# Rows of q and k ordered (d, part), softmax sums inverted once per batch, v loads and context stores on SyncE

## The diff under test

Four things change. (1) The loads of q and k give the 48 rows of a tile in the order (d, part) instead of (part, d), for both alike. (2) The sums of a batch are read back from DRAM during the attention as 128x64, inverted once and stored to a new DRAM tensor `inverse`; the last batch is done at the start of the next stage. (3) The next stages load that inverse (broadcast over 16 rows) where they loaded the sums, and their reciprocals of 128x512 go. (4) SyncE issues the v loads and context stores.

```diff
@@ HeadLoads.load
-                             rows.rearrange("s (d h) t -> s d (h t)", h=PER_TILE)).then_inc(self.s_loaded[r], 16)
+                             rows.rearrange("s (d h) t -> d s (h t)", h=PER_TILE)).then_inc(self.s_loaded[r], 16)
@@ module
+def sums_of(weighed, b):
+    return weighed[bass.ds(NG * b, NG), :, 1, 0].rearrange("g h (n t) -> (g h) n t", t=H * S // P)
@@ attention, SyncE
                 heads.load(sp, 0, 3)
+                heads.wait_stores(sp)
+                load_v(0, 0)
 
                 def step(i, r, turn):
...
                     if there(i, 1):
                         store_shifts(i + 1, (r + 1) % RING)
                         if not is_first(i):
-                            pool.wait_ge(s_pv, i)
+                            sp.wait_ge(s_pv, i)
                         load_v(turn + (r + 1) // RING, (r + 1) % RING)
                     if not is_first(i):
                         store_weighed(i - 1, r + 1)
@@ attention, GpSimd
+            @block.gpsimd
+            def _(pool):
+                def step(i, r, turn):
+                    if ends_batch(i, r, 1):
+                        for s in s_weighed:
+                            pool.wait_ge(s, 16 * 2 * turn)
+                        if not (isinstance(turn, int) and turn == 1):
+                            pool.wait_ge(s_inverse_out, 16 * (turn - 1))
+                        pool.dma_start(sums[:, :], sums_of(sh.weighed, turn - 1)).then_inc(s_sums, 16)
+                    if ends_batch(i, r, 3):
+                        pool.wait_ge(s_inverse, turn)
+                        pool.dma_start(sh.inverse[turn - 1], sums[:, :]).then_inc(s_inverse_out, 16)
+                each_group(pool, step, *BY_BATCH)
@@ attention, VectorE
                     if far:
-                        maxima(i + 2, r + 2, range(2, UNITS))
-                each_group(dve, step)
+                        maxima(i + 2, r + 2, range(2, UNITS // 2))
+                    if ends_batch(i, r, 2):
+                        wait_apart(dve, s_sums, 16 * turn)
+                        dve.reciprocal(sums[:, :], sums[:, :]).then_inc(s_inverse, 1)
+                    if far:
+                        maxima(i + 2, r + 2, range(UNITS // 2, UNITS))
+                each_group(dve, step, *BY_BATCH)
@@ Context
-            for n, dst in enumerate((self.ratio[p][k], self.sums[p][k])):
-                sp.dma_start(dst[:, :], groups[:, :, n].rearrange("g h c t -> (g h) c t")).then_inc(self.s_in[p], 16)
-
-    def invert(self, dve, b, p, half):
-        dve.wait_ge(self.s_in[p], 16 * 2 * KT * (half + 1))
+            sp.dma_start(self.ratio[p][k][:, :], groups[:, :, 0].rearrange("g h c t -> (g h) c t")).then_inc(self.s_in[p], 16)
+            rows = self.sh.inverse[b].rearrange("(h n) t -> h (n t)", h=H)[k * (H // KT):(k + 1) * (H // KT), :]
+            sp.dma_start(self.inverse[p][k][:, :], rows.unsqueeze(1).broadcast_to([H // KT, HD, S])).then_inc(self.s_in[p], 16)
+
+    def load_last_sums(self, sp):
+        sp.dma_start(self.sums[:, :], sums_of(self.sh.weighed, B - 1)).then_inc(self.s_sums, 16)
+
+    def invert_last(self, dve):
+        dve.wait_ge(self.s_sums, 16)
+        dve.reciprocal(self.sums[:, :], self.sums[:, :]).then_inc(self.s_inverse, 1)
+
+    def store_last(self, sp):
+        sp.wait_ge(self.s_inverse, 1)
+        sp.dma_start(self.sh.inverse[B - 1], self.sums[:, :]).then_inc(self.s_stored, 16)
+        sp.wait_ge(self.s_stored, 16)
+
+    def multiply(self, pool, b, p, half):
+        pool.wait_ge(self.s_in[p], 16 * 2 * KT * (half + 1))
         for k in range(KT):
-            dve.reciprocal(self.sums[p][k][:, :], self.sums[p][k][:, :]).then_inc(self.s_recip, 1)
...
```

More of the change, by code:

```diff
@@ L95, in __init__ @@
         self.weighed = nc.dram_tensor("weighed", [GROUPS, GH, 2, HD, S], F32, kind="Internal").ap()
+        self.inverse = nc.dram_tensor("inverse", [B, P, H * S // P], F32, kind="Internal").ap()
         self.v_ones = nc.dram_tensor("v_ones", [B, P, TT, H * 32], F32, kind="Internal").ap()
@@ L449 @@
 UNITS = TILES * KINDS
+RING = NG
 WEIGH_AT = {2: (0,), 5: (1, 3), 8: (2,)}
 TURN_AT = 3
+BY_BATCH = (RING + 2, 5)
 READY = {0: 6, 1: 8, 3: 8, 2: 10}
@@ L454 @@
 EARLIER = ((1, slice(0, P), slice(0, P)), (0, slice(0, TILE), slice(TILE, P)))
-RING = NG
 def bank_of(u):
@@ L570, in attention, with each_group, ends_batch @@
         s_weighed = [sem(f"weighed{i}") for i in two]
+        s_sums, s_inverse, s_inverse_out = sem("sums"), sem("inverse"), sem("inverse_out")
         weighed = [(s, 16 * (GROUPS // 2)) for s in s_weighed]
-        def each_group(eng, step, head=2):
+        sums = sb("sums", [P, H * S // P])
+        def each_group(eng, step, head=2, turns=(GROUPS - RING) // RING):
             for i in range(head):
                 step(i, i % RING, i // RING)
-            with eng.Fori(0, (GROUPS - RING) // RING) as t:
+            with eng.Fori(0, turns) as t:
                 for n in range(head, head + RING):
                     step(RING * t + n, n % RING, t + n // RING)
-            for i in range(GROUPS - RING + head, GROUPS):
+            for i in range(RING * turns + head, GROUPS):
                 step(i, i % RING, i // RING)
+        def ends_batch(i, r, after):
+            return r == after and not (isinstance(i, int) and i < RING)
         def there(i, n):
@@ L595, in store_shifts, with load_v, store_weighed @@
                                  shift_rows[r % 2][:, :].bitcast(F32)).then_inc(s_shifted[r], 16)
+                def load_v(b, r):
+                    sp.dma_start(v[r][:, :, :], v_ones[b, :, :, GH * 32 * r:GH * 32 * (r + 1)]).then_inc(s_v[r], 16)
+                def store_weighed(i, r):
+                    sp.wait_ge(s_raw, i + 2)
+                    sp.dma_start(sh.weighed[i].rearrange("h n c t -> (h n c) t"),
+                                   raw[r % 2][:, :]).then_inc(s_weighed[r % 2], 16)
                 heads.load(sp, 0, 2)
@@ L630, in step @@
                         store_weighed(i - 1, r + 1)
-                each_group(pool, step)
+                each_group(sp, step, head=1)
                 store_weighed(GROUPS - 1, GROUPS - 1)
-                for s, value in weighed:
+            @block.gpsimd
[11 more added lines that the diff above has]
+                each_group(pool, step, *BY_BATCH)
+                for s, value in weighed + [(s_inverse_out, 16 * (B - 1))]:
                     pool.wait_ge(s, value)
@@ L825, in __init__ @@
         self.sh, self.weighed, self.hi, self.lo = sh, weighed, hi, lo
-        self.sums = [[sb(f"sums{p}{k}") for k in range(KT)] for p in range(2)]
+        self.sums = ctx.enter_context(nc.sbuf_tensor(f"{name}_sums", [P, H * S // P], F32))
+        self.inverse = [[sb(f"inverse{p}{k}") for k in range(KT)] for p in range(2)]
         self.ratio = [[sb(f"ratio{p}{k}") for k in range(KT)] for p in range(2)]
         self.s_in = [sem(f"in{p}") for p in range(2)]
-        self.s_recip, self.s_ratio, self.s_hi, self.s_lo = sem("recip"), sem("ratio"), sem("hi"), sem("lo")
+        self.s_ratio, self.s_hi, self.s_lo = sem("ratio"), sem("hi"), sem("lo")
+        self.s_sums, self.s_inverse, self.s_stored = sem("sums"), sem("inverse"), sem("stored")
     def wait_stores(self, sp):
@@ L839, in load @@
             groups = self.sh.weighed[bass.ds(NG * b + k * (NG // KT), NG // KT)]
-            for n, dst in enumerate((self.ratio[p][k], self.sums[p][k])):
-                sp.dma_start(dst[:, :], groups[:, :, n].rearrange("g h c t -> (g h) c t")).then_inc(self.s_in[p], 16)
-    def invert(self, dve, b, p, half):
-        dve.wait_ge(self.s_in[p], 16 * 2 * KT * (half + 1))
+            sp.dma_start(self.ratio[p][k][:, :], groups[:, :, 0].rearrange("g h c t -> (g h) c t")).then_inc(self.s_in[p], 16)
[12 more added lines that the diff above has]
+        pool.wait_ge(self.s_in[p], 16 * 2 * KT * (half + 1))
         for k in range(KT):
-            dve.reciprocal(self.sums[p][k][:, :], self.sums[p][k][:, :]).then_inc(self.s_recip, 1)
-    def multiply(self, pool, b, p):
-        for k in range(KT):
-            pool.wait_ge(self.s_recip, KT * b + k + 1)
             wait_apart(pool, self.s_ratio, KT * b + k)
-            pool.tensor_tensor(self.ratio[p][k][:, :], self.ratio[p][k][:, :], self.sums[p][k][:, :],
+            pool.tensor_tensor(self.ratio[p][k][:, :], self.ratio[p][k][:, :], self.inverse[p][k][:, :],
                                ALU.mult).then_inc(self.s_ratio, 1)
@@ L888, in _ @@
                 context.load(sp, 1, 1)
+                context.load_last_sums(sp)
+                context.store_last(sp)
                 def step(b, p, half, first, last):
@@ L905, in _ @@
                 pool.wait_ge(s_zero, 4 * KT)
-                context.multiply(pool, 0, 0)
+                context.multiply(pool, 0, 0, 0)
                 def step(b, p, half, first, last):
                     if not last:
-                        context.multiply(pool, b + 1, 1 - p)
```

(5 more changed lines are left out.)

## The computation

```python
x = L0_attn_a_x                                        # (8, 512, 256)
x = x + attn_a(layernorm(x))
x = x + ffn(layernorm(x)); x = x + attn_b(layernorm(x)); x = x + ffn(layernorm(x))

def attn_a(x):
    qkv = x @ Wqkv_w.T + Wqkv_b
    q, k, v = qkv.reshape(b, s, 3, 16, 16) split
    ctx = causal_attn(q, k, v)                         # softmax(q k^T / 4, masked) v
    q2 = conv1d(ctx, conv_w, width 3) + conv_b
    ctx2 = causal_attn(q2, k, v)
    return ctx2 @ out_w.T + out_b
```

## Where the time went without the edit

| | |
|---|---|
| time, median of 3 runs (lowest to highest) | 2022.04 us (2016.47 to 2028.52) |
| time of the profiled execution, its span | 2014.66 us, 2013.0 us |
| busy share PE / PEld / DVE / ACT / POOL | 74% / 54% / 54% / 39% / 13% |
| granted clock of TensorE, mean | 0.824 |
| first attention, 200 to 400 us: PE busy, DVE busy, clock, DMA share | 136.44 us, 95.79 us, 0.78, 0.26 |
| convolution, 640 to 760 us: PE busy, DVE busy, clock | 87.47 us, 75.34 us, 0.75 |
| output projection, 1250 to 1400 us: PE busy, DVE busy, clock | 93.87 us, 109.53 us, 0.74 |
| last stages, 1400 to 2013 us: PE busy, clock | 567.87 us, 0.96 |
| DMA over the span; fastest of 40 slices | 80 GB/s; 354 GB/s |
| DMA by queue: hardware dynamic (SyncE's), software dynamic (GpSimd's) | 127.58 MB, 33.56 MB |
| k and q loads, issues and size | 128 and 128, 192.0 KB each |
| v loads and context stores, issues and size | 64 and 64, 256.0 KB each |

### Its profile

The page is one execution under the profiler, slowest core; times in us unless marked ns, Lnnn a source line. Parts: engine busy times, 40 slices in busy tenths (PEclk is TensorE's granted clock), DMA queues, the critical chain, the costliest instruction groups (busy, mean ns, idle before and its releaser), DMA issues. The chain is left out here.

```text
span 2013.0 us, 31666 instructions
## 1 busy us (share of the span) xinstructions
PE 1493.7 (74%) x10596; PEld 1077.7 (54%) x10596; DVE 1091.9 (54%) x1899; ACT 781.1 (39%) x1279; POOL 265.7 (13%) x316
## 2 busy tenths in 40 slices
PE   6847766676667777667667644469998899978999
PEld 5734433343335544334334323357887777756887
DVE  6645544444428755344445438875656566645444
ACT  3204433443441224344344341125555344424554
POOL 3000100100102201010010013330000222211000
PEclk8867877777888858677777776769999899988999
DMA  8952222222225532222222223100000000000000
GB/s 291 354 215 93 90 87 95 91 83 92 90 75 184 197 107 100 87 89 80 92 91 82 89 82 105 62 21 0 1 0 0 4 1 0 0 1 11 22 21 32
DMA packets 65505, 161.97 MB, mean 80 GB/s; under 512 B 6432, under 2 KB 16288, under 8 KB 64160
## 3 DMA queue, kind: packets, MB, share of 16 engines
q1 hardware_dynamic: 55200, 127.58, 17.4%
q0 software_dynamic: 10240, 33.56, 5.1%
HBM read 93.49 MB, written 67.11 MB: 80 GB/s over the span
## 5 line engine op out<-in xcount | busy, mean ns | idle before, releaser
L677 DVE TENSOR_REDUCE attn_block_max<-bank 128x4 f32<-128x512 f32 x640 | 414.2, 683 | 366.8 <-PE bank L732 361.6
L651 ACT ACTIVATE attn_probs<-bank 128x512 f32<-128x512 f32 x640 | 355.2, 597 | 561.3 <-PE bank L732 558.4
L752 PE MATMUL bank<-q,k 49*128 49x512 f32 (+3 forms) x1024 | 343.1, 416 | 278.0 <-DMA q<-attn_shift_rows 187.8
L739 PE MATMUL bank<-k,q 48*128 48x512 f32 (+3 forms) x1024 | 367.5, 448 | 22.2 <-PEq L275 16.0
L1324 PE MATMUL bank<-xt_sb,ffn_w 128*128 128x512 f32 (+1 forms) x1536 | 372.4, 403 | 5.1 <-POOL ffn_w L1208 5.1
L752 PEld LDWEIGHTS bank<-q,k 49*128 49x128 f32 x1024 | 189.5, 219 | 343.7 <-DMA q<-attn_shift_rows 151.4
L1324 PEld LDWEIGHTS bank<-xt_sb,ffn_w 128*128 128x128 f32 x1536 | 292.2, 192 | 75.3 <-POOL ffn_w L1208 5.3
L1268 DVE TENSOR_TENSOR ffn_acc<-ffn_acc,ffn_relu 128x512 f32<-128x512 f32 x224 | 154.2, 691 | 178.7 <-ACT ffn_relu L1230 178.7
L1230 ACT ACTIVATE ffn_relu<-bank,ffn_bias_e,ffn_share 128x512 f32<-128x512 f32 x224 | 174.3, 778 | 151.3 <-PE bank L1324 151.3
L732 PE MATMUL bank<-later,pick 64*128 64x128 bf16 (+2 forms) x1280 | 224.4, 264 | 0.0
L732 PE MATMUL bank<-earlier,pick 64*128 64x128 bf16 (+2 forms) x1280 | 217.2, 258 | 0.0
(11 more groups left out here) (146 smaller groups left out, 1707.8 us busy)
## 6 DMA issues: line engine op xcount, KB each, us to landing
k<-k_parts SPq DMA_DIRECT2D x128, 192.0 KB
q<-q_parts SPq DMA_DIRECT2D x128, 192.0 KB
attn_v<-v_ones POOLq DMA_DIRECT2D x64, 256.0 KB, 7.2
weighed<-attn_raw POOLq DMA_DIRECT2D x64, 256.0 KB, 6.2
q_parts<-qkv_out_parts SPq DMA_DIRECT2D x16, 512.0 KB, 4.8
k_parts<-qkv_out_parts SPq DMA_DIRECT2D x16, 512.0 KB, 4.1
v_ones<-qkv_v SPq DMA_DIRECT2D x8, 1024.0 KB, 7.0
q_parts<-conv_out_parts SPq DMA_DIRECT2D x16, 512.0 KB, 3.2
```

Of the source, the lines that this page charges most:

```text
L651: act.activation(probs[r % 2][:, u, :], exp_bank[bank_of(u)][:, :], ACT.Exp, scale=SCALE).then_inc(s_exp_read, 1)
L677: dve.tensor_reduce(out, blocks, AX.X, ALU.max).then_inc(s_max_read, 1)
L739: pe.matmul(max_bank[bank_of(u)][:, c:c + w], q[r][at:at + ROWS, h, qt * P:(qt + 1) * P], k[r][at:at + ROWS, h, 0:w], start=(c == 0), stop ...
L752: pe.matmul(exp_bank[bank_of(u)][:, c:c + w], k[r][at:at + ROWS + 1, h, kt * P:(kt + 1) * P], q[r][at:at + ROWS + 1, h, kt * P:S], start=( ...
```

## A guess before measuring

TensorE was taken to set the pace in both attentions, starved by transfers: 2022 less 245 (stalls), 110 (clock) and 40 us (reciprocals) gives 1627 us, range 1545 to 1745 us.

## Timing with the edit

Faster: a run takes 22.0% less time than it did.

The changed kernel took 1578.58 us (median of 4 runs, 1576.37 to 1580.68), against 2025.28 us for the kernel before in the same session. The ratio is 0.780, with a 95% interval of 0.777 to 0.783. The profiled execution has a span of 1577.4 us, where the one before had 2013.0 us. In the session of the last experiment four of seven executions of the kernel before were slow by over 1.5%; its times and ratio there are those of the other three.

What follows compares the result with a forecast made beforehand.

Steps and rivals of the forecast that it cites:

- The main cause: Loads of q and k in both attentions: three engines of sixteen carry them; d outermost cuts about 10 us to 3-4.
- The attentions' sum: Both attentions: 245 us of TensorE's stalls gone, plus 110 us from the clock.
- the 36 stalls: TensorE's waits in both attentions: 187.8 us for the row of shifts, 81.1 us for q loads, each up to 10.1 us.
- the reserve of 24 us: Attentions: only 245 of 269 us of stalls taken as gone, since DVE and scores' banks end some instead.
- the clock: After each attention stall, 6.5 us of work at half clock loses about 3.2 us; 110 of 115 us regained.
- The output projection: Stage behind the second attention: removing 52.5 us of DVE reciprocals gives 25 us, as DVE is in the chain.
- The convolution: Stage behind the first attention: removing 52.5 us of reciprocals gives 15 us, as TensorE mostly has other work.
- The move of v loads and context stores to SyncE: SyncE in the attentions: adds 0.56 us of issue each, in time in which SyncE waits anyway.
- strongest way to a slower kernel: Attentions: row order doesn't decide engines, stalls stay, SyncE's added issues cost 71 us in 64 groups; 2053 us, slower 0.02.

Runs made afterwards that it cites:

- the last experiment: Kernel before with only the v loads and context stores issued by SyncE, old row order and old inversion: 1940.58 us, ratio 0.968 to the kernel before.

## Looking back

### Why the prediction was right, and where a term was off

**The main cause was named rightly.** The loads of q and k gave the DMA a source of three pieces (the three parts) of 16 rows each, and the DMA share stood at 0.19 and 74 to 80 GB/s while they ran, which is that of three busy engines in sixteen. At 76 GB/s the 768 KB for a group of 4 heads take about 10 us, more than the 8.5 us in which the changed kernel does a group. The 8 KB row of shifts that TensorE waits for was issued behind them, and in one stall TensorE could go on only 14.6 us after its issue. With 16 pieces of three rows, a share up to 0.96 was reached. The change of that one line alone took the kernel from 2021.9 to 1647.8 us. Three DMAs for each load, with the rows in the tile left as they were, took it to 1652.5 us, so the new order in which TensorE reads isn't needed for the gain. The Trainium skill's page "DMA: Bandwidth & Descriptors", section "Why a DMA increments its semaphore by 16 and not by 1", states the rule: the number of engines is the largest one up to 16 that divides the slowest dimension of both patterns. By that rule the source of 3 pieces against 48 rows gives 3, and 16 against 48 gives 16; the trace agrees, with 0.19 for 3/16. The profile shows the mean over the 16 engines and not the single ones, so that it was three of them is read from this share.

**The attentions' sum came out within 2 us, in part by luck.** The forecast was 245 us of stalls and 110 us of clock, 355 us together; the two attentions lost 353.4 us. But 12.0 us of these are no stall of the attention: they are the wait for the first product of the next stage (51.0 us before, 39.0 us after), ahead of which VectorE no longer inverts two tiles of 128x512 (6.6 us). Between two kernels that differ in the inversion alone these waits fell from 53.0 to 42.3 us. And one of the 36 stalls, 7.7 us long, ended with the head, at 148 us. The rest are two terms off in opposite ways. The waits for transfers fell from 268.9 to 0.7 us, and only 6.5 us of that went into longer waits for ScalarE; the reserve of 24 us kept for new waits was hardly needed. The busy time of the same matmuls fell from 642.8 to 555.5 us, so the clock gave 87 us and not 110: 2.4 us for each of the 36 stalls, where the forecast took 3.2. Summed over windows of 2 us, TensorE's busy time at the lower clock fell from about 262 to 57 us in the attentions. That is 5.7 us for each stall where 6.5 were said, and each microsecond of it became 0.43 us shorter at the full clock, where half had been said. The mean clock was 0.95 in the first attention after and 0.90 in the second, where it had been 0.77 and 0.74. A stall took it from 1.00 to 0.50, 2.4 to 1.2 GHz, and in the windows at 304 to 312 us of the kernel after, with TensorE busy, it was at 1.00. The Trainium skill, "TensorE: Matmul & The Clock Gate", section "What's actually happening", says that the throttled state is the default and activity lifts it. This trace agrees in these windows. It also has a stretch that is otherwise: from 516 to 532 us of the kernel after TensorE was busy for 15.96 of 16 us, and the clock was at 0.50 throughout.

**The output projection was under-sized: 25 us forecast, 43.0 us measured.** This is the term that failed most. In that stage VectorE is the bottleneck. Before, it was busy 114.1 of 140 us there, with two reciprocals of 128x512 (3.3 us each) for each batch; after, 68.9 of 96 us. The work taken off VectorE there was 45.2 us, the stage lost 43.0 us, and VectorE's idle time stayed as it was (25.9 and 27.1 us). So nearly all of the work was on the path, and the forecast gave it only half. The convolution lost 18.2 us where 15 was said. There TensorE is the busier engine (74.0 of 93 us before, 70.5 of 75 us after), and most of the 49 us taken off VectorE were no gain. The inversion once per batch, measured as the difference of two kernels that differ in it alone, gave 14.5 us in the convolution and 42.6 us in the projection, and 48.1 us in the whole kernel (1647.8 against 1599.7 us).

**The head, all that comes ahead of the first attention, gave 18.9 us, and the forecast had only the 7.7 us of its stall.** With the order of rows changed alone, the head fell from 148.0 to 130.5 us, so nearly all of it comes from the same line. The stall of 7.7 us on the first row of shifts is gone. Two other waits of TensorE fell in the head as well, from 16.0 to 11.9 us and from 8.4 to 1.6 us; why these did wasn't looked into.

**The move of v loads and context stores to SyncE was said to cost and to give nothing.** With the new order of rows this is nearly so: the changed kernel with these transfers back on GpSimd took 1599.7 us against 1578.6 us, and 14.6 us more in the attentions. With the old order of rows the same move alone gave some 69 us (1940.6 against 2009.2 us by the medians, 65.8 us in the attentions of the trace), when the transfers were the bottleneck. How it did so wasn't taken apart. The prediction's strongest way to a slower kernel had two steps. The first, that the order of rows doesn't decide how fast a load is, is refuted by the kernel with that line alone. The second, that two more issues of 0.56 us on SyncE stand ahead of the next loads, for 71 us in all, didn't show: even with the slow loads the move made the kernel faster. The store's issue took SyncE 0.35 us and the v load's 0.61 us, and in the changed kernel SyncE stood 228.9 us waiting for ScalarE's copy of the values.

The difference of 48 us between the 1627 us forecast and the 1578.6 us measured is thus, stage by stage, the head (19), the output projection (18), the convolution (3), the rest (2), less 2 for the attentions; the other 8 lie in the start from the median of 2022 us, where the profiled span was 2013.0 us.

### What to carry to other kernels

A stretch in which an engine waits for a DMA while the DMA share stands still at a small multiple of one sixteenth was, in this case, a load that few DMA engines carried. Look at the outermost dimension of its source and destination before looking at bytes. Here both cures worked: to reorder it, and to cut the load in three, so that sixteen pieces stand outermost. Count for such a stall what it costs after it too, since TensorE came back at half clock: here 87 us of slower matmuls beside 269 us of waits. And size the removal of work by the engine that bounds each stage: the same 52 us of reciprocals were worth 43 us in one stage and 15 in the other. Parts of a change that work on the same stall don't add up: the one line was worth 374 us first and 298 us last.

### What the runs showed of the hardware that wasn't expected

The same v loads and context stores came in more and smaller packets when SyncE issued them. The queue rows of the page (packets, MB, share of 16 engines), first the changed kernel with these transfers back on GpSimd:

```profile
q1 hardware_dynamic: 59104, 127.72, 26.6%
q0 software_dynamic: 11136, 34.48, 7.7%
```

With SyncE the one queue has 102112 packets: 43,008 more for 33.6 MB more, about 780 B each, where GpSimd's queue needed 10,240 (3.3 KB each). The share is 35.5% of 1577.4 us, 560 us, against 26.6 + 7.7 = 34.3% of 1593.2 us, 546 us. They landed sooner nevertheless, the v loads in 3.7 us instead of 6.3 and the stores in 2.0 instead of 3.5. They were also issued at other moments of a group, so the queue alone isn't shown to be the reason: with the old order of rows the stores landed in 3.1 us instead of 6.2, but the v loads in 7.6 us instead of 7.2.

The number of packets on SyncE's queue was only 3,328 lower with the old order of rows than with the new one (55,200 in the kernel before, 58,528 with that one line changed). So the share rose without the loads of q and k being cut into much smaller pieces.
